# A two-layer recurrent kernel: the body ahead of the first sequence and the body behind the last get an order of work of their own

## The chip, the cores and the metric

The kernel runs on one core of a Trainium2 chip. The core has five engines with instruction queues of their own: TensorE (PE in the profile, with PEld for its weight loads), VectorE (DVE), ScalarE (ACT), GpSimd (POOL) and SyncE (SP), which issues DMAs. They meet only in semaphores. The metric is the device time of the whole program in microseconds; smaller is better.

## The reference

The input is 8 sequences of 1024 tokens of 128 values. Two layers follow, each of the form `x + s * silu(ffn)`, with both branches fed by `xn = layernorm(x)`:

- Layer 0, `s`: `proj = xn @ in_proj_w.T` gives x and a gate z (256 channels each); a causal convolution of 4 taps and silu on x; `x @ x_proj_w.T` gives 64 values for dt and 16 each for B and C; `dt = softplus(dt_low @ dt_proj_w.T + b)`; then the recurrence `h = h * exp(dt*A) + dt * B * x`, `y = sum_n h * C` over 16 states per channel, `y + x * D`, times `silu(z)`, times the output matrix.
- Layer 0, FFN: the 4 best of 16 experts of 32 hidden units by sigmoid score, with the scores normalised.
- Layer 1, `s`: the same kind of recurrence (dt from the full 256 channels, clipped), times silu(z), a layer norm over 256 channels with gain and bias, and the output matrix.
- Layer 1, FFN: the best of 8 experts of 512 hidden units, `relu(x @ w1 + b1) @ w2 + b2`.

## The kernel before

All is float32 except the three bf16 parts that B is split into. Work is cut into **bodies**: `over_bodies` runs `body(g, like)` for like = -1, 0, ..., 16 (some in loops). In body `like` the recurrence of sequence `like` runs as 32 units (2 channel halves x 16 states), beside it the **front** of sequence like+1 (projections, conv, dt, FFN of layer 0), the norm of sequence like+2 (`act_norm`, `pool_norm`) and the **back** of sequence like-1 (`dve_take_y`, transposes yT, output matmuls out0 and out1, addition to x). Body -1 has only a front; body 16 has only a back. Sixteen sequences in this count are 8 in layer 0 and 8 in layer 1.

Each unit k of the recurrence is: ACT makes `decay` (L954), PE spreads a row of B into PSUM (`pe_b`, L920), DVE multiplies it with u (the "inject", L971) and scans (L986), POOL multiplies with C (L993), PE sums by transposes (L938). ACT works three units ahead.

The order on each engine is written out by hand. `FRONT[f]` and `BACK[f]` list (unit, name, bank): at which unit k a matmul group of the front or the back is issued and which of the two side PSUM banks it fills; `S_...` constants give the units of what follows on other engines, `FFN_AT = (12, 2)` puts the FFN tile j (score, turn, values) at units 12+2j to 14+2j. An engine goes through k = 0..31 and within k through a fixed list of functions, so what stands earlier in the list holds back what stands later, even in body -1, where no recurrence paces it. A group waits until its bank's last user has been copied out. The first body used the tables of layer 0 and the last those of layer 1, as every other body.

In body -1, ACT ran: mean and mean of squares of x (L569, L574), reciprocal root by Ln and Exp (L578, L580), xn (L589), the copies of the transposes (L602), conv results (L606) and z (L611), `act_prepare`, silu of x (L670) and z (L676) at unit 13 with a table load before (and one after, L683), the copies of proj (L651, L652), mid (L619), dt (L630, L631) and its softplus (L638 to L641, L659), and the copies of the FFN tiles (L691, L697). At units 28 and 29 it made the statistics of the next x, and then the first decays. In body 16, ACT copied the transposes and made mean and squares of the layer norm over 256 channels (L1118, L1126); `dve_back` made both halves of the output (L1087), then one product with g over all tokens (L1094), POOL one addition (L1105), SP one store.

Of the kernel before, what the change touches and what calls it, by code (L numbers as in the profile page):

```python
# [21 lines left out]
ALU = mybir.AluOpType  # L22
# [7 lines left out]
P = 128  # L30
# [28 lines left out]
def build(nc, T, out):  # L59
    ctx = ExitStack()  # L60
    with ctx:
# [6 lines left out]
        def sem(name):  # L68
# [101 lines left out]
        shift_col = hs[0][:, P:P + CH * P].rearrange("p (c d) -> p c d", c=CH)  # L170
        out_mean = sb("out_mean", [P, TILES])
# [46 lines left out]
        back_step1, back_done = sem("back_step1"), sem("back_done")  # L218
        back_act = sem("back_act")
# [15 lines left out]
        AT = [{n: k for k, n, _ in FRONT[f] + BACK[f]} for f in range(2)]  # L235

        AFTER_B = [{0, 1, 2, 3, 4, 13, 15, 17, 19, 21, 23, 25}, {0, 1, 3, 8, 14, 15, 16, 17, 22, 23}]
        BLOCKS_AFTER_B = {14, 15, 20, 21, 22}
        FIRST_LOGITS, FFN_AT = 11, (12, 2)
# [9 lines left out]
        def plan(like):  # L249

            return 0 if layer_at(like + 1) == 0 else 1
# [4 lines left out]
        def uses(like):  # L256

            b, f = layer_at(like - 1), layer_at(like + 1)
            F = [] if f is None else list(FRONT[f])
            if like == -1:  # L260
                F = [v for v in F if v[1] != "logits"] + [(FIRST_LOGITS, n, j) for k, n, j in F if n == "logits"]
# [69 lines left out]
        def sp_back(sp, like, layer, s, g, k):  # L331
# [4 lines left out]
            if k == S_ADD[plan(like)] + 1:  # L336
# [109 lines left out]
        S_GATE, S_SILU_X = (7, 2), (13, 12)  # L446
        S_SILU_Z, S_MUL, S_ADD = (13, 19), 21, (10, 22)
        S_REST, S_SP, S_U = (19, 23), ((22, 26), (21, 26)), (28, 28)
        MID, LOW, S_LOW = (0, 2 * NS), (2 * NS, 4 * NS), (22, 26)

        def sp_front(sp, B, layer, s, g, q, k):
            if k == AT[layer]["proj1"] + 2:
# [4 lines left out]
        def at(layer, k, names):  # L457

            return [n for n in names if AT[layer][n] == k]

        def logits_step(B, layer):

            return FIRST_LOGITS if B[1] == -1 else AT[layer]["logits"]

# [10 lines left out]
        def pe_front(pe, B, layer, s, g, q, k):  # L475
            for name in at(layer, k, ("tr0", "tr1")):
                n = int(name[2])
                pe.wait_ge(xn_ready, 2 * g + 1 + n)
# [5 lines left out]
            if B[1] != -1:  # L484
                pe_logits(pe, B, layer, k)
# [1031 lines left out]
```

## Time and profile before

| | us |
|---|---|
| median of 3 runs (2310.76 to 2315.41) | 2313.67 |
| the profiled execution | 2313.18 |
| its span (first to last instruction) | 2311.3 |

| engine | busy us | share of span |
|---|---|---|
| PE | 1905.5 | 82% |
| DVE | 2047.5 | 89% |
| ACT | 1527.2 | 66% |
| POOL | 1763.6 | 76% |

The profile of one execution has a row for each instruction or group: when it started, how long it took, what the engine waited for before it. The granted clock is TensorE's, as a share of 2.4 GHz. The first inject of the recurrence starts 94.21 us into the span, and the last scan ends at 2277.3 us.

### The profile page before, as it was taken

The numbers are of one execution on the slowest core, as the hardware profiler recorded it, in microseconds if no ns is written. First come the engines' busy times: TensorE is split into PE (matmuls) and PEld (weight loads), VectorE is DVE, ScalarE is ACT, GpSimd is POOL, SyncE is SP. The second block draws the span as 40 slices with busy tenths as digits, with TensorE's granted clock in tenths as the row PEclk, the third lists the DMA queues.
The fourth block names the chain that finished last, engine by engine and source line by source line (L and its number), as shares of the span: only waits on it lengthen the run. The fifth ranks groups of instructions, "written<-read, shape, count | busy, mean of one in ns | idle before, by whom it ended". The sixth has DMA issues, their size and how long they took to land.

```text
span 2311.3 us, 34384 instructions
## 1 busy us (share of the span) xinstructions
PE 1905.5 (82%) x10872; PEld 1383.9 (60%) x10872; DVE 2047.5 (89%) x1868; ACT 1527.2 (66%) x3026; POOL 1763.6 (76%) x836
## 2 busy tenths in 40 slices
PE   6687888878787888877699897987979989898785
PEld 3454655655565655555376675765767667676664
DVE  3499999999999899998898999998999999998994
ACT  4657574765757575664758768686686876868553
POOL 0469787886969778788967968878687786877864
PEclk9898998989899898989799898998989989899797
DMA  1344444444444444444456656665666665666673
GB/s 45 123 150 148 164 158 148 161 160 155 157 165 155 156 157 155 157 149 160 168 196 231 217 202 218 218 222 191 211 214 215 222 212 194 225 211 215 209 249 100
DMA packets 193981, 414.05 MB, mean 179 GB/s; under 512 B 21312, under 2 KB 105600, under 8 KB 193792
## 3 DMA queue, kind: packets, MB, share of 16 engines
q1 hardware_dynamic: 187744, 402.46, 50.9%
q0 software_dynamic: 4096, 8.40, 1.2%
q8 instruction: 95, 1.56, 0.3%
q10 hardware_dynamic: 1952, 0.87, 0.1%
q14 instruction: 94, 0.77, 0.1%
HBM read 387.14 MB, written 24.51 MB: 178 GB/s over the span
## 4 chain that ended last, share of the span: by engine, by line
PE 37%; issue 20%; POOL 20%; DVE 12%; ACT 9%; DMA 1%; ACTq 0%; POOLq 0%; DVEq 0%; SPq 0%
POOL weighted L993 11%; PE y_ps L938 8%; PE side_ps L493 7%; DVE hs L986 4%; DVE b_ps L971 4%; PE b_ps L920 4%; PE side_ps L392 3%; PE side_ps L500 3%; PE side_ps L382 2%; POOL dt L1034 2%; PE side_ps L1061 1%; PE side_ps L538 1%; PE side_ps L525 1%; POOL u L1025 1%; PE side_ps L561 1%
## 5 line engine op out<-in xcount | busy, mean ns | idle before, releaser
L993 POOL TENSOR_TENSOR weighted<-hs,c_sb 128x1024 f32<-128x1024 f32 x512 | 1235.7, 2418 | 417.6 <-DVE hs L986 342.5
L986 DVE TENSOR_TENSOR_SCAN hs<-decay,b_ps 128x1024 f32<-128x1024 f32 x480 | 1095.9, 2283 | 21.1 <-DVE b_ps L971 0.5
L971 DVE TENSOR_TENSOR b_ps<-u,b_ps 128x1024 f32<-128x1024 f32 x480 | 582.1, 1213 | 94.1 <-PE b_ps L920 60.8
L938 PE MATMUL y_ps<-ident,weighted 128*128 128x128 f32 x4096 | 602.7, 296 | 18.7 <-POOL weighted L993 17.1
L938 PEld LDWEIGHTS y_ps<-ident,weighted 128*128 128x128 f32 x4096 | 532.8, 155 | 101.9 <-POOL weighted L993 29.2
L954 ACT ACTIVATE decay<-dt,A 128x1024 f32<-128x1024 f32 x480 | 548.0, 1145 | 39.0 <-DVE hs L986 36.7
L920 PE MATMUL b_ps<-parts,spread 96*128 96x512 bf16 x960 | 316.6, 414 | 132.3 <-DVE hs L986 121.6
L493 PE MATMUL side_ps<-xnT,conv_mm 128*128 128x512 f32 x512 | 238.8, 610 | 1.5 <-ACT xl L606 0.8
L920 PEld LDWEIGHTS b_ps<-parts,spread 96*128 96x128 bf16 x960 | 85.0, 103 | 227.9 <-DVE hs L986 128.2
L493 PEld LDWEIGHTS side_ps<-xnT,conv_mm 128*128 128x128 f32 x512 | 96.2, 196 | 104.2 <-issue 97.9
L392 PE MATMUL side_ps<-block_xT,expert 128*128 128x128 f32 x960 | 145.7, 301 | 13.0 <-ACT block_y L406 12.4
L606 ACT ACTIVATE xl<-side_ps,conv_b 128x512 f32<-128x512 f32 x64 | 43.9, 686 | 161.1 <-PE side_ps L493 161.1
L392 PEld LDWEIGHTS side_ps<-block_xT,expert 128*128 128x128 f32 x960 | 135.0, 217 | 18.4 <-ACT block_y L406 10.3
L589 ACT ACTIVATE xn<-x_tok,nmr,rstd 128x128 f32<-128x128 f32 x128 | 52.4, 482 | 76.4 <-POOL nmr L596 76.4
L411 ACT ACTIVATE values<-side_ps,expert 128x128 f32<-128x128 f32 x224 | 63.5, 364 | 57.3 <-PE side_ps L392 57.3
L980 DVE TENSOR_TENSOR_SCAN hs<-b_ps,decay 128x1024 f32<-128x1024 f32 x32 | 73.2, 2288 | 27.7 <-POOL decay L897 20.4
L561 PEld LDWEIGHTS side_ps<-values,expert 128*128 128x128 f32 x512 | 71.5, 205 | 37.3 <-ACT expert L691 28.5
L546 PE MATMUL side_ps<-keys,xnT 128*128 128x512 f32 x128 | 72.4, 648 | 23.0 <-ACT dt L631 15.6
L561 PE MATMUL side_ps<-values,expert 128*128 128x128 f32 x512 | 73.9, 291 | 18.7 <-ACT expert L691 18.7
L411 ACT ACTIVATE keys<-side_ps,expert 128x128 f32<-128x128 f32 x256 | 72.7, 366 | 21.6 <-PE side_ps L392 21.2
L404 ACT ACTIVATE block_xT<-side_ps 128x128 f32<-128x128 f32 x120 | 33.1, 276 | 79.2 <-PE side_ps L384 73.3
L382 PE MATMUL side_ps<-expert,keys 128*128 128x128 f32 x512 | 70.6, 283 | 10.6 <-ACT keys L411 10.6
(174 smaller groups left out, 2955.5 us busy)
## 6 DMA issues: line engine op xcount, KB each, us to landing
c_sb<-bc_rows SPq DMA_DIRECT2D x512, 512.0 KB, 3.8
expert<-in_experts SPq DMA_DIRECT2D x120, 578.0 KB, 3.9
decay<-bc_rows SPq DMA_DIRECT2D x32, 512.0 KB, 4.8
block_x<-sorted_x SPq DMA_DIRECT2D x120, 64.0 KB, 3.2
sorted_y<-block_y SPq DMA_DIRECT2D x120, 64.0 KB, 2.0
x_tok<-in_x SPq DMA_DIRECT2D x8, 512.0 KB, 4.5
x_back<-in_x SPq DMA_DIRECT2D x8, 512.0 KB, 5.3
x<-x_back SPq DMA_DIRECT2D x8, 512.0 KB, 3.2
```

The lines of the kernel that those rows point to most:

```text
L382: pe.matmul(bank[:, 0:DM], hidden[n % 2][:, m * P:(m + 1) * P], expert[n % 2][:, FF + m * DM:FF + (m + 1) * DM], start=(m == 0), stop=False)
L392: mm = pe.matmul(bank[:, m * P:(m + 1) * P], expert[i % 2][:, m * P:(m + 1) * P], block_xT[i % 2][:, :], start=True, stop=True)
L411: a = act.activation(hidden[i % 2][:, m * P:(m + 1) * P], bank[:, m * P:(m + 1) * P], ACT.Relu, bias=expert[i % 2][:, 2 * FF + m:2 * FF + ...
L493: mm = pe.matmul(bank[:, :], conv_mm[layer][:, c, tap, :], xnT[:, col:col + HALF], start=(tap == 0), stop=(tap == TAPS - 1))
L561: mm = pe.matmul(bank[:, 0:DM], scoredT[j % 2][:, m * P:(m + 1) * P], values[:, m, :], start=(m == 0), stop=(m == 3))
L920: mm = pe.matmul(b_ps[kb % 2][:, cols], spread[:, n, :], parts[side][:, cols], start=True, stop=True)
L938: mm = pe.matmul(y_ps[:, cols], weighted[third(kr)][:, cols], ident[:, :], is_transpose=True, start=(layer == 1 and n == 0 and j % 4 == 0) ...
L954: act.activation(decay[ka % 4][:, :], dt[p if own else 1 - p][:, c, :], ACT.Exp, scale=A[layer][:, c, n:n + 1]).then_inc(decay_ready, 1)
L971: dve.tensor_tensor(b_ps[k % 2][:, :], u[:, c, :], b_ps[k % 2][:, :], ALU.mult).then_inc(inject_ready, 1)
L980: dve.tensor_tensor_scan(hs[third(k)][:, :], b_ps[k % 2][:, :], pool_inject[:, :], 0.0, ALU.mult, ALU.add)\
L986: dve.tensor_tensor_scan(hs[third(k)][:, :], decay[k % 4][:, :], b_ps[k % 2][:, :], 0.0, ALU.mult, ALU.add)\
L993: pool.tensor_tensor(weighted[third(k)][:, :], hs[third(k)][:, :], c_sb[k % 4][:, :], ALU.mult)\
```

## The change

A third plan (index 2) is added to `FRONT`, `BACK`, `AFTER_B` and the `S_` constants. `plan` returns it for body -1 and body 16, `front_plan` for the front of body -1. In it the conv groups take turns between the banks, proj0 and proj1 stand at units 9 and 10, silu of x at unit 6, z2 and z3 at 11 and 12, dt at 13 to 19, the softplus steps at 16 and 20. The FFN tiles keep their units. In body -1 the z groups are copied by DVE, and their silu moves into ACT's queue at unit 13 of body 0. Both statistics of x in body -1 and before it are made on DVE (`bn_stats`, `bn_aggr`), and DVE makes the second half of the first xn. Pad stores of SP move from unit 24 to 4, the load of the second x from 25 to 20, the first B spread from unit 31 to 24, the preparation steps from 12 to 15 to 8 and 10. In body 16, DVE makes the statistics of the layer norm, and product, addition and store go by halves of the tokens, product and addition both on DVE.

```diff
+            [(0, "tr0", 0), (1, "tr1", 1), (2, "x00", 0), (3, "x01", 1), (4, "x10", 0), (5, "logits", 1), (6, "x11", 0),
+             (7, "z0", 1), (8, "z1", 0), (9, "proj0", 1), (10, "proj1", 0), (11, "z2", 1), (12, "z3", 1),
+             (13, "dt00", 0), (15, "dt01", 0), (17, "dt10", 0), (19, "dt11", 0)],
...
+            [(3, "yT0", 0), (3, "yT1", 1), (4, "yT2", 0), (4, "yT3", 1), (5, "out0", 0), (6, "out1", 1)],
...
-        FIRST_LOGITS, FFN_AT = 11, (12, 2)
+        FFN_AT = (12, 2)
...
-            return 0 if layer_at(like + 1) == 0 else 1
+            return 2 if like in (-1, 2 * SEQS) else 0 if layer_at(like + 1) == 0 else 1
+
+        def front_plan(like):
+            return 2 if like == -1 else layer_at(like + 1)
...
+            if like == 2 * SEQS:
+                if k in (S_ADD[2], S_ADD[2] + 1):
+                    n = k - S_ADD[2]
+                    tiles = slice(4 * n, 4 * n + 4)
+                    sp.wait_ge(back_done, g + 1 + n)
+                    sp.dma_start(rows(x_dst[layer], s)[:, tiles, :], x_back[:, tiles, :]).then_inc(stored, 16)
...
-        S_GATE, S_SILU_X = (7, 2), (13, 12)
-        S_SILU_Z, S_MUL, S_ADD = (13, 19), 21, (10, 22)
-        S_REST, S_SP, S_U = (19, 23), ((22, 26), (21, 26)), (28, 28)
-        MID, LOW, S_LOW = (0, 2 * NS), (2 * NS, 4 * NS), (22, 26)
+        FIRST_LOAD, FIRST_STATS, FIRST_RSTD, FIRST_SHIFT, FIRST_B = 20, 24, 26, 27, 24
+        S_GATE, S_SILU_X = (7, 2, 5), (13, 12, 6)
+        S_SILU_Z, S_MUL, S_ADD = (13, 19, 6), 21, (10, 22, 6)
+        S_REST, S_SP, S_U = (19, 23, 11), ((22, 26), (21, 26), (16, 20)), (28, 28, 21)
+        MID, LOW, S_LOW = (0, 2 * NS), (2 * NS, 4 * NS), (22, 26, 14)
...
-                pe.wait_ge(xn_ready, 2 * g + 1 + n)
+                pe.wait_ge(xn_ready, 2 * g + 2 if B[1] == -1 else 2 * g + 1 + n)
...
+        def dve_first_stats(dve, g):
+            dve.wait_ge(x_in, 16 * (g + 1))
+            for j in range(TILES):
+                i = dve.bn_stats(last_stats[:, j, :], x_tok[:, j, :])
+            i.then_inc(first_step, 1)
+            wait_apart(dve, first_step, 2 * g + 1)
+            for j in range(TILES):
+                i = dve.bn_aggr(last_mv[:, j, :], last_stats[:, j, :])
+            i.then_inc(first_step, 1)
+            wait_apart(dve, first_step, 2 * g + 2)
+            dve.tensor_scalar(minus_mean[:, :], last_mv[:, :, 0], -1.0, None, ALU.mult).then_inc(squares_ready, 1)
+
+        def act_first_rstd(act, g):
+            act.wait_ge(squares_ready, g + 1)
+            act.activation(rstd[:, :], last_mv[:, :, 1], ACT.Ln, bias=eps[:, 0:1]).then_inc(rstd_ready, 1)
+            act.wait_ge(rstd_ready, 2 * g + 1)
+            act.activation(rstd[:, :], rstd[:, :], ACT.Exp, scale=-0.5).then_inc(rstd_ready, 1)
+
+        def dve_first_norm(dve):
+            dve.wait_ge(nmr_ready, 1)
+            for j in range(4, TILES):
+                i = dve.tensor_scalar(xn[:, j, :], x_tok[:, j, :], rstd[:, j:j + 1], nmr[:, j:j + 1], ALU.mult, ALU.add)
+            i.then_inc(xn_ready, 1)
...
+                if like == 0:
+                    for name in ("z1", "z3"):
+                        taken(act, (-1, -1), name)
+                    for n in range(2):
+                        act.activation(zs[0][:, 4 * n:4 * n + 4, :], zs[0][:, 4 * n:4 * n + 4, :], ACT.Silu)
...
+            for name in at(f, k, ("z0", "z1", "z2", "z3")) if B[1] == -1 else []:
+                b = int(name[1])
+                bank, done = take(dve, B, name)
+                dve.tensor_copy(zs[q][:, 2 * b:2 * b + 2, :], bank[:, :].rearrange("p (j d) -> p j d", j=2)).then_inc(done, 1)
...
+            last = B[1] == 2 * SEQS
+            if last and k == 2:
+                dve.wait_ge(y_taken, 2 * g + 2)
+                for j in range(TILES):
+                    i = dve.bn_stats(last_stats[:, j, :], zs[p][:, j, :])
+                i.then_inc(last_step, 1)
+                wait_apart(dve, last_step, 1)
+                for j in range(TILES):
+                    i = dve.bn_aggr(last_mv[:, j, :], last_stats[:, j, :])
+                i.then_inc(last_step, 1)
...
+                if last:
+                    tiles = slice(4 * n, 4 * n + 4)
+                    taken(dve, B, f"out{n}")
+                    dve.wait_ge(g_ready, g + 1)
+                    dve.tensor_tensor(sum_tok[:, tiles, :], sum_tok[:, tiles, :], g_tok[p][:, tiles, :], ALU.mult).then_inc(back_step1, 1)
+                    dve.wait_ge(back_step1, s + 1 + n)
+                    dve.wait_ge(x_back_in, 16 * (g + 1))
+                    dve.tensor_tensor(x_back[:, tiles, :], x_back[:, tiles, :], sum_tok[:, tiles, :], ALU.add).then_inc(back_done, 1)
...
+            if last and k == 4:
+                act.wait_ge(last_step, 2)
+                act.activation(out_r[:, :], last_mv[:, :, 1], ACT.Ln, bias=eps[:, 0:1]).then_inc(back_act, 1)
+                act.wait_ge(back_act, 2 * s + 1)
+                act.activation(out_r[:, :], out_r[:, :], ACT.Exp, scale=-0.5).then_inc(back_act, 1)
...
-                    if like == -1 and k == 24:
+                    if like == -1 and k == 4:
                         zero_padding()
...
-                if k == 12:
+                if k == 8:
                     pe.wait_ge(prep, PREP_PLAIN)
                     spread_taps(1)
                     column_sums(0, [shift_col[:, c, :] for c in range(CH)])
-                if k == 14:
+                if k == 10:
...
-                    pe_b(pe, g, k, like % 2, like)
+                    if like != -1:
+                        pe_b(pe, g, k, like % 2, like)
+                    elif k == FIRST_B:
+                        pe_b(pe, g, UNITS - 1, like % 2, like)
...
-            for k in (E_MEAN, E_RSTD) + E_NORM:
-                act_norm(act, 0, 0, 0, k)
+            act_first_rstd(act, 0)
+            act_norm(act, 0, 0, 0, E_NORM[0])
...
+                        elif k == FIRST_RSTD:
+                            act_first_rstd(act, g + 2)
+                        elif k == FIRST_SHIFT + 1:
+                            act_norm(act, layer, s, g + 2, E_NORM[0])
...
+                    if k == FIRST_STATS:
+                        dve_first_stats(dve, 1)
```

## Rows read from the trace of the kernel before

**Rows 1.** Chain of waits, first body: start us, us, engine and line.
```profile
11.66 3.19 ACT scrap L574 x16
15.74 3.19 ACT xn L589 x8
20.09 11.84 PE side_ps L493 x24
...
86.16 2.33 ACT scrap L569 x16
...
94.21 1.24 DVE b_ps L971
```

**Rows 2.** Timeline of the first body, DVE: start us, us, operation.
```profile
8.50 0.17 DVE L1382 MEMSET wanted<- 128x128 f32 x1
...
43.16 0.70 DVE L727 MAX8 top<-probs 128x8 f32<-128x16 f32 x8
...
45.49 0.29 DVE L740 SCALAR_TENSOR_TENSOR share<-replaced,probs 128x128 f32<-128x128 f32 x1
...
75.66 0.69 DVE L712 SCALAR_TENSOR_TENSOR expert<-side_ps,share 128x512 f32<-128x512 f32 x1 [4.10 <-PE side_ps L546]
```

**Rows 3.** Timeline of the first body, PE.
```profile
32.70 3.70 PE L493 MATMUL side_ps<-xnT,conv_mm 128*128 128x512 f32 x8 [0.78 <-ACT xl L606]
...
39.49 1.93 PE L472 MATMUL side_ps<-sel_w,xnT 128*128 128x16 f32 x16 [0.32 <-ACT zs L611]
...
43.60 2.08 PE L546 MATMUL side_ps<-keys,xnT 128*128 128x512 f32 x2 [0.69 <-ACT zs L611]
45.47 2.61 PE L1202 MATMUL b_ps<-weighted,hs 128*128 128x512 f32 x4
...
57.58 1.93 PE L525 MATMUL side_ps<-xl,x_w 128*96 128x512 f32 x4
```

**Rows 4.** Timeline of the first body, ACT.
```profile
44.86 2.00 ACT L670 ACTIVATE xl<-xl 128x1024 f32<-128x1024 f32 x2
...
70.02 1.07 ACT L638 ACTIVATE sp_e<-x_tok 128x1024 f32<-128x1024 f32 x1
```

**Rows 5.** Timeline of body 0 around its unit 13, ACT and DVE.
```profile
155.05 1.14 ACT L954 ACTIVATE decay<-dt,A 128x1024 f32<-128x1024 f32 x1
...
160.66 1.21 DVE L971 TENSOR_TENSOR b_ps<-u,b_ps 128x1024 f32<-128x1024 f32 x1
```

**Rows 6.** Timeline of the last body, DVE and PE.
```profile
2281.76 1.22 DVE L1040 TENSOR_TENSOR zs<-zs,y_ps 128x1024 f32<-128x1024 f32 x1 [4.49 <-PE y_ps L938]
2299.53 1.13 DVE L1087 SCALAR_TENSOR_TENSOR sum_tok<-side_ps,out_r,bias_out 128x128 f32<-128x128 f32 x4 [16.55 <-PE side_ps L1061]
...
2304.01 1.23 DVE L1094 TENSOR_TENSOR sum_tok<-sum_tok,g_tok 128x1024 f32<-128x1024 f32 x1
...
2295.64 3.78 PE L1061 MATMUL side_ps<-out_w,dt 128*128 128x128 f32 x16 [0.69 <-ACT dt L1111]
```

**Rows 7.** Timeline of the last body, ACT, POOL and SP's queue.
```profile
2295.60 1.28 ACT L682 ACT_TABLE_LOAD   x1
...
2288.63 0.94 POOL L440 DMA_INDIRECT g_tok<-sorted_y,slot_of  x1 [0.30 <-issue]
...
2307.68 0.39 SPq L339 DMA_DIRECT2D out_x<-x_back  x1
```

**Rows 8.** DMA issues of the last 37 us, to landing; then all gathers of the run.
```profile
g_tok<-sorted_y,slot_of POOLq DMA_INDIRECT x8, 2.5
...
L440 POOL DMA_INDIRECT g_tok<-sorted_y,slot_of x64: 940/958/1015, 1306.3 to 2288.6; - x64
```

**Rows 9.** Timeline, first take of y in bodies 0, 5 and 6.
```profile
169.32 1.22 DVE L1040 TENSOR_TENSOR zs<-zs,y_ps 128x1024 f32<-128x1024 f32 x1
...
828.23 1.22 DVE L1040 TENSOR_TENSOR zs<-zs,y_ps 128x1024 f32<-128x1024 f32 x1
...
962.38 1.22 DVE L1040 TENSOR_TENSOR zs<-zs,y_ps 128x1024 f32<-128x1024 f32 x1
```

More of the change, by code:

```diff
@@ L258, in uses @@
             b, f = layer_at(like - 1), layer_at(like + 1)
-            F = [] if f is None else list(FRONT[f])
-            if like == -1:
-                F = [v for v in F if v[1] != "logits"] + [(FIRST_LOGITS, n, j) for k, n, j in F if n == "logits"]
+            F = [] if f is None else list(FRONT[front_plan(like)])
             U = [(k, 0, n, j) for k, n, j in (BLOCK if layer_at(like) == 1 else [])] \
@@ L483, in pe_front @@
             w = in_w if layer == 0 else side_w
-            if B[1] != -1:
-                pe_logits(pe, B, layer, k)
-            for name in at(layer, k, ("x00", "x01", "x10", "x11")):
+            pe_logits(pe, B, layer, k)
+            for name in at(f, k, ("x00", "x01", "x10", "x11")):
                 c, t = int(name[1]), int(name[2])
@@ L518, in pe_front @@
                 mm.then_inc(done, 1)
-            for name in at(layer, k, ("proj0", "proj1")):
+            for name in at(f, k, ("proj0", "proj1")):
                 t = int(name[4])
@@ L527, in pe_front @@
                 mm.then_inc(done, 1)
-            for name in at(layer, k, ("dt00", "dt01", "dt10", "dt11")):
+            for name in at(f, k, ("dt00", "dt01", "dt10", "dt11")):
                 c, t = int(name[2]), int(name[3])
@@ L602, in act_front @@
                 act.activation(xnT[:, TAPS + n * HALF:TAPS + (n + 1) * HALF], bank[:, :], ACT.Copy).then_inc(done, 1)
-            for name in at(layer, k, ("x00", "x01", "x10", "x11")):
+            for name in at(f, k, ("x00", "x01", "x10", "x11")):
                 c, t = int(name[1]), int(name[2])
@@ L607, in act_front @@
                                bias=conv_b[layer][:, c:c + 1]).then_inc(done, 1)
-            for name in at(layer, k, ("z0", "z1", "z2", "z3")):
+            for name in at(f, k, ("z0", "z1", "z2", "z3")) if B[1] != -1 else []:
                 b = int(name[1])
@@ L641, in act_front @@
                     act.activation(sp_e[c], sp_e[c], ACT.Ln, bias=1.0).then_inc(high_ln, 1)
-            for name in at(layer, k, ("proj0", "proj1")):
+            for name in at(f, k, ("proj0", "proj1")):
                 t = int(name[4])
@@ L1089, in dve_back @@
                 i.then_inc(done, 1)
-            if layer == 1 and k == S_MUL:
+                if last:
[6 more added lines that the diff above has]
+                    dve.tensor_tensor(x_back[:, tiles, :], x_back[:, tiles, :], sum_tok[:, tiles, :], ALU.add).then_inc(back_done, 1)
+            if layer == 1 and k == S_MUL and not last:
                 taken(dve, B, "out0")
@@ L1111, in act_back @@
                 act.activation(dt[p][:, c, t * HALF:(t + 1) * HALF], bank[:, :], ACT.Copy).then_inc(done, 1)
-            if layer == 1 and k in (3, 4):
+            last = B[1] == 2 * SEQS
+            if layer == 1 and k in (3, 4) and not last:
                 if k == 3:
@@ L1119, in act_back @@
                 i.then_inc(out_mean_ready, 1)
-            if layer == 1 and k in (5, 6):
+            if layer == 1 and k in (5, 6) and not last:
                 if k == 5:
@@ L1127, in act_back @@
                 i.then_inc(out_squares_ready, 1)
-            if layer == 1 and k == 7:
+            if last and k == 4:
[3 more added lines that the diff above has]
+                act.activation(out_r[:, :], out_r[:, :], ACT.Exp, scale=-0.5).then_inc(back_act, 1)
+            if layer == 1 and k == 7 and not last:
                 act.wait_ge(out_squares_ready, 2 * s + 2)
@@ L1189, in body @@
                         sp_front(sp, (g, like), layer, s, g + 1, (like + 1) % 2, k)
-                    if like + 2 < 2 * SEQS and k == E_LOAD:
+                    if like + 2 < 2 * SEQS and k == (E_LOAD if like != -1 else FIRST_LOAD):
                         layer, s = local(g + 2, like + 2)
```

88 lines of the change are left out of this document (48 added, 40 removed).

## The prediction

> **What bounds the kernel now.** I read the busy shares first (DVE 89%, no other above 82%), then the timeline of each engine in the first and last bodies, then the chain of waits. From 94.21 to 2277.3 us the recurrence runs and DVE sets the pace; the change leaves bodies 1 to 15 as they are. What it can shorten are the two ends, where DVE mostly waits: 94.2 us ahead of the first inject and 34 us behind the last scan. In the first, the chain [rows 1] goes through ACT's statistics and xn, the conv matmuls of PE, the FFN tiles, ACT's second statistics and the first decay. The tiles paced themselves: score by PE, product by DVE, turn by PE, copy by ACT, values by PE, all over two banks that the dt groups share, with about 4.8 us from tile to tile beside dt (4.10 idle and 0.69 busy [rows 2]). At the end, the chain goes through ACT's statistics, to the output matmuls at 2295.64, DVE's three steps, a POOL addition and a store [rows 6, 7].
>
> **Prices of what is new.** No row shows bn_stats or bn_aggr. Nearest are DVE's 0.29 for 128x128 and 1.22 for 128x1024 [rows 2, 6]: 1.04 ns per column over some 0.16 us, of which about 0.07 overlaps when instructions follow each other without a wait. So 0.22 for a bn_stats over 128 columns, 0.36 over 256, and 0.09 for a bn_aggr as for a MAX8 (0.70 for eight [rows 2]). Below, 8 bn_stats can't well take less than eight MAX8, 0.7 us; above, ACT's way (mean and squares, 2.33 + 3.19 [rows 1]) bounds the set at 5.5. I take 3.1 us for eight bn_stats, eight bn_aggr, two small copies and the negation, since the 0.29 row is nearest. A z copy on DVE is 0.69 like the other 128x512 with a PSUM input [rows 2]. For PE I take 0.44 for a record of 512 columns (3.5 for the eight of a warm conv group, between 11.84 / 3 and 3.70 with its wait [rows 1, 3]) and in proportion for z; for ACT 0.6 for 512 columns, from 1.0 for 1024 [rows 4].
>
> **The head, step by step.** (1) DVE ends its memsets at 8.7 [rows 2]; x has landed. Statistics to 11.8; the conv weights (1.4 us) and its four xn follow to 14.4. ACT's Ln and Exp 0.5, POOL's product 0.25, four xn 1.6 (3.19 for eight [rows 1]): 14.4 too. (2) From the first transposes to the first conv matmul take 2.2: 16.7, against 20.09 [rows 1]. 3.4 us are won; 2.5 if all four bn prices are 0.9 higher. (3) Three conv groups 11.84 [rows 1] to 28.6, logits 1.93 [rows 3], x11 3.5 (its 3.70 row includes a half cold start [rows 3]): 34.0, against 36.4. The logits in front of x11 cost 1.9 on this path, and two bank waits go (0.78 [rows 3]). (4) ACT's copy 0.75, table load 1.28 [rows 7], silu of x 2.0 [rows 4]: ready at 38.0. PE has z0 and z1 (2.0), the second spread 2.6 [rows 3] and column sums (0.6, an estimate for four short records) in its queue and comes at 38.6; that is the later one. (5) proj0 and proj1, 1.8 each (1.93 with drain [rows 3]), to 42.2; ACT's two copies of 0.6 each behind proj1 end at 43.4. The second column sums wait for no one: DVE finished the gain steps behind its z copies at 41.4. 0.7: PE at 42.9. (6) z2, DVE's copy, z3 in the same bank: 1.0 + 0.8 + 1.0 = 2.8. Here DVE does what ACT did, and z3 waits for it. Score0 starts at 45.7, against 43.6 before: it is later, but no proj group and no z silu stand between the tiles any more.
> (7) The tiles. Tiles 0 to 4 carry dt and softplus. Walking two banks and the queues of PE, DVE and ACT: score1 49.9, score2 54.2 (dt01 ahead of it), score3 59.1 (ACT's first softplus, three of 1.0 [rows 4], holds back a values copy), score4 63.6, score5 68.0 (second softplus). POOL makes u ahead of the second softplus sum now, so ACT waits 0.7 for that at 70.2. Then without dt: score6 70.95, score7 74.9. DVE's second statistics (3.1) stand between product 6 and product 7: product 7 ends at 77.6 instead of 76.6. Turn7, its copy, values7 and its copy: 80.3. (8) ACT: four xn 1.6, first decay 1.1 [rows 5]: 83.0. The inject starts at 83.1, against 94.21 [rows 1]: **11.1 us** earlier. DVE, the B spread (72 us) and the second dt (75.7) are then long ready. The statistics of 2.33 + 3.19 + 0.5 on ACT just ahead of the decay are most of it: they lie beside tile 7 now.
> SP moves: the 30 pad stores (14 us of issue) go from ahead of the x load to the time of the conv, when SP has nothing else; the row store behind proj1 and the load of x at 64 are then free, and four C loads follow it. x is needed at 74. Cover is 5 us; without it the statistics and tile 7 would wait.
>
> **Body 0.** Two silus of z (2.0 [rows 4]) are added to ACT's stretch between table loads. Hidden if ACT's lead holds: decay 16 is made at 155.05 and used at 160.66 [rows 5], 4.5 us of slack after its end. But the copy of tile 0's turn is behind the silu on ACT, the values matmuls wait for it on PE, and the next B spreads are behind those: these may come late for an inject. Between 0 and 2.0; I take **+0.5**, since decay keeps its slack and a spread is issued about a unit ahead. Nothing is won by the earlier xn there: conv x00 of body 0 stands behind a B spread that waits for scan 1.
>
> **The tail.** Take of y ends at 2283.0 [rows 6]. DVE's statistics 3.6 + copies 0.3: 2287.0. PE's four transpose groups take turns over two banks (4 records each, 1.1 at the low clock with the drain, from 3.78 for 16 [rows 6]; copies beside): all copied at 2287.9. ACT's Ln and Exp to 2288.4. out0 takes 3.78 at the low clock [rows 6], half of it at the high one: done at 2291.1 at the latest, and its 1.13 on DVE ends by 2292.3. Now g is late. The last gather is issued at 2288.63 [rows 7] and lands after 2.5 [rows 8]: 2291.1. Table load 1.28 and silu 1.06 [rows 7] come behind it on ACT (before, they lay there unseen, because ACT reached them at 2295.60): g is ready at 2293.5. Product and addition of a half, 0.66 each: 2294.9. The second half 1.13 + 0.66 + 0.66 and 0.1 of gaps: 2297.45. The old store went from 2307.68 to the span's end in 3.6 [rows 7]; half the bytes, between 2.5 (a 64 KB gather [rows 8]) and 3.6, I take 3.0: 2300.5, so **10.8 us** less. If the table load is issued ahead of the wait for the gathers it is 1.3 more; if the statistics on DVE cost 3 us more, 0.3 less is won, since g covers 2.7 of it (ACT reaches the gathers' wait at 2288.4, they land at 2291.1).
>
> A rule that speaks against it: gathers and DVE. The statistics now run on DVE while POOL issues five of the eight gathers that have become the bound. The trace has 64 gather issues of 940 to 1015 ns [rows 8], with DVE scans beside the others: at most 0.07 each, five times: 0.4 us. The Trainium skill ("GPSIMD Engine Reference", "Key points") says that GpSimd shares its SBUF interfaces with VectorE and is in contention with instructions that read two SBUF inputs or run in a two-port mode. By the rule the last gather is later and the tail gives 10.4; by the 0.94 row 10.8.
>
> **Sum.** -11.1 + 0.5 - 10.8 = -21.4 on the span of 2311.3, and so 2291.8 for the profiled execution (2313.18). The median of the runs shown is 0.5 above that: **2292.3 us**.
>
> **The rivals.**
> A. The tiles don't get denser. If from score0 at 45.7 to the last copy the old 42.2 us pass (43.6 to 85.9), the ACT statistics alone are won behind them: the inject comes 7.9 later than worked out, at 91: 2300.2. For it: the tile loop is a chain through three engines, and dt and softplus are still in it. Against it: proj twice and their copies (3 us each) and the wait for the z silu have left it. In part, half of it, 2296. Chance of 2296 to 2302: 0.13.
> B. The end is bound otherwise: gathers seen late (landings reach beyond 2.5 when DMA is busy), out_r late because bn_stats is dear. 1 to 3 us: 2293.3 to 2295.3, inside the range.
> C. More is won: table load ahead of the wait (1.3), a high clock already in the first conv group (11.84 less three times 3.5 is 1.3 [rows 1]), tiles without dt at a still shorter step: 2287 to 2289. Chance 0.13.
> D. Slower than before. The middle is not the same to the clock: body for body, layer 0 takes 131.8 on the mean of five and 134.15 in the next ((828.23-169.32)/5; 962.38-828.23 [rows 9]). The code is one; what differs can only be its timing against clock and DMA. If the shifted start put all 16 bodies into the dear phase: 16 x 2.3 = 37 us lost for 21.4 won, 2329. It decides from 10 such bodies on. Against it: three runs lie within 4.7 us, so phases average out. Chance 0.02; a part of it, 3 to 8 us lost, 0.08.
> E. The change does not do what it says: z copies sit behind the gate steps of DVE and PE waits there. The gate took from the end of the logits, 41.4 [rows 3], to the share at 45.49 [rows 2] and six short steps, 5.7 us in all: in the walk 30.5 to 36.2. So z0's copy ends at 36.8, and its bank is wanted at 38.6: 1.8 us of cover. Were they 3 us longer, 1.2 lost: inside the range.
>
> **How the numbers follow.** My forecast (2288.5 to 2296) 0.64, C 0.13, A 0.13, D in part 0.08, D whole 0.02. For 8 in 10, the range goes from 2287 to 2300. About 0.2% (4.6 us) is what a measurement of this kernel can tell from no change. All cases but D whole lie at least 9 us under 2313.67, save a sum of A and D: faster 0.95, same 0.03, slower 0.02.
>
> **What would show it.** First inject near 83 (A: 88 or later). First conv matmul at 16.7 (20 if the statistics brought nothing). Score0 near 45.7, and DVE's second statistics ending before 77. ACT from the last values copy to decay in under 3 us. From the take of y in body 0 to that in body 15, as before within 4 us (D: more). The table load of the last body starting at 2291 minus what the head won, right behind the last gather, and 17.5 us from the end of the last take of y to the end of the span (28.3 before). It is wrong if the first inject comes after 89 or the tail takes over 21 us.

## The result

| | before | after |
|---|---|---|
| median of 4 runs, us | 2312.64 (2310.76 to 2315.41) | 2284.93 (2279.21 to 2293.31) |
| ratio of the runs | | 0.9887, 95% interval 0.9863 to 0.9911 |
| span of the profiled execution, us | 2311.3 | 2277.4 |

The forecast was 2292.3, with a range from 2287 to 2300. The direction was right, but the median is 7.4 us under the forecast and 2.1 us below the range. A second set of six runs of the same kernel (e1 below) had a median of 2287.05. All ten lie between 2278.9 and 2294.0, with a mean of 2286.5 and a standard deviation of 6.1. The kernel before, run beside every experiment and as e9, lay between 2304.2 and 2318.7 (53 runs, mean 2311.2). The mean gain is therefore 24.7 us, give or take 4 (twice 6.1/sqrt(10)), where 21.4 were forecast. The median of all ten, 2287.05, would lie just inside the range.

The profiled execution is one of the fastest. Its span is 33.9 us shorter, and that splits into three stretches. They are bounded by the first inject, the first take of y (in body 0) and the last one:

| stretch | before | after | difference | forecast |
|---|---|---|---|---|
| start to first inject | 94.21 | 80.97 | -13.2 | -11.1 |
| first inject to first take | 75.1 | 76.35 | +1.2 | +0.5 |
| first to last take ("the middle") | 2112.4 | 2102.9 | -9.5 | 0 |
| end of last take to end | 28.3 | 15.95 | -12.35 | -10.8 |

### The profile page after: what moved, and what is told of

Same layout as the page of the kernel before. It is cut to its first block, busy times and chain, and to the rows that moved or that the text cites. A ratio compares the mean times of both kernels' runs of the same rounds, so it can differ in the third digit from the quotient of the medians.

```text
span 2277.4 us, 34349 instructions
## 1 busy us (share of the span) xinstructions
PE 1897.5 (83%) x10872; PEld 1375.7 (60%) x10872; DVE 2068.7 (91%) x1934; ACT 1504.2 (66%) x2922; POOL 1762.7 (77%) x835
## 4 chain that ended last, share of the span: by engine, by line
PE 35%; issue 19%; POOL 19%; DVE 13%; ACT 10%; POOLq 0%; DVEq 0%; ACTq 0%; DMA 0%
POOL weighted L1042 11%; PE y_ps L987 8%; PE side_ps L507 6%; DVE hs L1035 5%; DVE b_ps L1020 4%; PE b_ps L969 4%; PE side_ps L405 3%; PE side_ps L395 2%; PE side_ps L514 2%; POOL dt L1084 2%; ACT decay L1003 1%; PE side_ps L1111 1%; PE side_ps L550 1%; PE side_ps L397 1%; POOL decay L946 1%
## 5 line engine op out<-in xcount | busy, mean ns | idle before, releaser
L1020 DVE TENSOR_TENSOR b_ps<-u,b_ps 128x1024 f32<-128x1024 f32 x480 | 581.7, 1212 | 80.3 <-PE b_ps L969 50.6
L987 PE MATMUL y_ps<-ident,weighted 128*128 128x128 f32 x4096 | 594.5, 293 | 16.5 <-POOL weighted L1042 14.7
L987 PEld LDWEIGHTS y_ps<-ident,weighted 128*128 128x128 f32 x4096 | 524.6, 153 | 98.7 <-POOL weighted L1042 26.0
L1003 ACT ACTIVATE decay<-dt,A 128x1024 f32<-128x1024 f32 x480 | 548.0, 1145 | 38.6 <-DVE hs L1035 37.6
L507 PE MATMUL side_ps<-xnT,conv_mm 128*128 128x512 f32 x512 | 243.9, 621 | 0.9 <-ACT dt L1179 0.7
L573 PEld LDWEIGHTS side_ps<-values,expert 128*128 128x128 f32 x512 | 70.9, 203 | 36.9 <-ACT expert L735 28.3
L946 POOL TENSOR_TENSOR decay<-u,decay 128x1024 f32<-128x1024 f32 x32 | 75.7, 2364 | 0.2 <-DMA decay<-bc_rows 0.2
```

The costliest lines, as they stand in the source:

```text
L507: mm = pe.matmul(bank[:, :], conv_mm[layer][:, c, tap, :], xnT[:, col:col + HALF], start=(tap == 0), stop=(tap == TAPS - 1))
L573: mm = pe.matmul(bank[:, 0:DM], scoredT[j % 2][:, m * P:(m + 1) * P], values[:, m, :], start=(m == 0), stop=(m == 3))
L946: pool.tensor_tensor(pool_inject[:, :], u[:, c, :], pool_inject[:, :], ALU.mult).then_inc(pool_inject_ready, 1)
L987: mm = pe.matmul(y_ps[:, cols], weighted[third(kr)][:, cols], ident[:, :], is_transpose=True, start=(layer == 1 and n == 0 and j % 4 == 0) ...
L1003: act.activation(decay[ka % 4][:, :], dt[p if own else 1 - p][:, c, :], ACT.Exp, scale=A[layer][:, c, n:n + 1]).then_inc(decay_ready, 1)
L1020: dve.tensor_tensor(b_ps[k % 2][:, :], u[:, c, :], b_ps[k % 2][:, :], ALU.mult).then_inc(inject_ready, 1)
```

## The profile after

DVE in the first body (start us, us, operation, idle before and its releaser):

```profile
8.83 1.64 DVE L582 BATCH_NORM_STATS2 last_stats<-x_tok 128x6 f32<-128x128 f32 x8
10.51 0.15 DVE L307 COPY idle<-idle 128x1 f32<-128x1 f32 x1
10.58 0.63 DVE L586 BATCH_NORM_AGGREGATE last_mv<-last_stats 128x2 f32<-128x6 f32 x8
...
44.86 0.69 DVE L756 SCALAR_TENSOR_TENSOR expert<-side_ps,share 128x512 f32<-128x512 f32 x1 [0.24 <-PE side_ps L558]
...
72.10 1.64 DVE L582 BATCH_NORM_STATS2 last_stats<-x_tok 128x6 f32<-128x128 f32 x8
...
80.97 1.23 DVE L1020 TENSOR_TENSOR b_ps<-u,b_ps 128x1024 f32<-128x1024 f32 x1 [5.64 <-issue]
```

PE in the same body (the counterpart of [rows 3]):

```profile
15.69 11.92 PE L507 MATMUL side_ps<-xnT,conv_mm 128*128 128x512 f32 x24 [0.17 <-DVE hs L1425]
27.45 1.85 PE L486 MATMUL side_ps<-sel_w,xnT 128*128 128x16 f32 x16
29.15 3.68 PE L507 MATMUL side_ps<-xnT,conv_mm 128*128 128x512 f32 x8
32.67 2.07 PE L514 MATMUL side_ps<-in_w,xnT 128*128 128x256 f32 x8
34.58 1.88 PE L1276 MATMUL b_ps<-weighted,hs 128*128 128x512 f32 x4
36.29 0.61 PE L1282 MATMUL b_ps<-out_w,hs 128*128 128x128 f32 x4
36.92 3.67 PE L537 MATMUL side_ps<-xl,x_w 128*96 128x512 f32 x8
```

Read both against the walk of the prediction. Eight bn_stats take 1.64 and eight bn_aggr 0.63, so the set ends at 11.5 (11.8 in the walk). The first conv matmul starts at 15.69 (16.7). The second spread takes 1.88 at the high clock, where the walk took the 2.61 of a stretch partly at the low one [rows 3], so proj0 starts at 36.92 (38.6). PE waited 0.2 us for ACT's silu just before it, so ACT was the later of the two there, and not PE as in the walk. Score0 starts at 43.73 on PE, and DVE takes it at 44.86. From there on the tiles keep the step of the walk. The first inject is at 80.97 instead of 83.1.

The last body, on DVE, and then on ACT (the counterparts of [rows 6] and [rows 7]):

```profile
2260.23 1.22 DVE L1090 TENSOR_TENSOR zs<-zs,y_ps 128x1024 f32<-128x1024 f32 x1 [4.48 <-PE y_ps L987]
2261.49 2.71 DVE L1122 BATCH_NORM_STATS2 last_stats<-zs 128x6 f32<-128x256 f32 x8
...
2267.33 1.13 DVE L1147 SCALAR_TENSOR_TENSOR sum_tok<-side_ps,out_r,bias_out 128x128 f32<-128x128 f32 x4 [2.40 <-PE side_ps L1111]
2270.74 0.69 DVE L1154 TENSOR_TENSOR sum_tok<-sum_tok,g_tok 128x512 f32<-128x512 f32 x1 [2.28 <-ACT g_tok L726]
...
2273.96 0.69 DVE L1157 TENSOR_TENSOR x_back<-x_back,sum_tok 128x512 f32<-128x512 f32 x1
```

```profile
2265.83 0.21 ACT L1201 ACTIVATE out_r<-out_r 128x8 f32<-128x8 f32 x1
2266.05 1.28 ACT L726 ACT_TABLE_LOAD   x1
2269.58 1.06 ACT L726 ACTIVATE g_tok<-g_tok 128x1024 f32<-128x1024 f32 x1 [2.25 <-DMA g_tok<-sorted_y,slot_of]
```

The new bound is seen as forecast: DVE waits 2.28 us for g, and ACT waits for the gathers. But the table load runs ahead of that wait, right behind Exp, and ends at 2267.33, 2.25 us before ACT can go on. From the last add's end (2274.65) to the end of the span are 2.75 us, where I took 3.0.

## The experiments

A remark on reading them: the total of one run scatters by several us, so small terms are read from the stretches of the profiles, and totals only as means over 4 to 12 runs.

**e1, the changed kernel again.** No edit.

> The changed kernel once more, nothing altered. Its four runs lay at 2279.2, 2279.3, 2290.6 and 2293.3, and in the profiled one the middle (first take of y in body 0 to the last take) was 9.5 us shorter than before (2102.9 against 2112.4), though no instruction of bodies 1 to 15 differs. Theory 1, scatter: the middle varies from execution to execution by 10 us and more and has nothing to do with the edits; then the new runs fall between 2279 and 2293 again, and the new profile shows a middle that may be anything from 2102 to 2114, while head (first inject at 81.0 within 0.2) and tail (15.95 us from the end of the last take to the end of the span, within 0.3) repeat. Theory 2, the shifted start: the middle is shorter by 9 us for good; then it repeats at 2103 within 2 us, and the total at 2279.

Measured: 2278.9 to 2294.0, median 2287.05. In its profile (span 2288.3) the first inject is at 82.16, the stretch to the first take 77.95, the middle 2110.05, the tail 16.9. The middle is 7 us longer than in the first profile of the same program, so theory 2 falls: the 9.5 us do not come with the change for good. Head and tail repeated less well than expected, too. In the head, products 1 and 2 of the FFN tiles came 5.0 and 5.5 us behind their predecessors (4.4 in the first profile). In the tail, PE's last transposes ahead of the take of y took 1.09 us and not 1.97, so that the last take ended 0.9 us earlier against the gathers. From the issue of the first gather to the end of the span are 19.2 us here and 19.1 there.

**e2, the head alone.** Body 16 as before:

```diff
-            return 2 if like in (-1, 2 * SEQS) else 0 if layer_at(like + 1) == 0 else 1
+            return 2 if like == -1 else 0 if layer_at(like + 1) == 0 else 1
...
-            last = B[1] == 2 * SEQS
+            last = False
```

> Only the first body's part of the change; body 16 as before. By the two profiles the head gives 13.2 us to the first inject and loses 1.2 of it in body 0, so 12.0; tail 28.3 us as before. Theory 1 (scatter of the middle): 12 us under the kernel before on the mean, about 2300.6, with a wider spread than it. Theory 2 (the shifted start shortens the middle): 21 us under it, 2291, as the start is shifted just as in the whole change.

Measured: median 2299.86 against 2309.36 for the kernel before (ratio 0.9947, 0.9927 to 0.9968); means 2299.6 and 2310.5, so 11 us. First inject 81.87, stretch to the first take 78.3, middle 2112.1, tail 28.4. That speaks for theory 1: the head is worth 9 to 12 us (12.3 less 3.2 in this profile, 13.2 less 1.2 in the first), and this profile's middle is as long as before in spite of the shifted start.

**e3, the tail alone.** Kernel before, with `BACK[2]`, `last` and the stores by halves, and

```diff
-            return 0 if layer_at(like + 1) == 0 else 1
+            return 2 if like == 2 * SEQS else 0 if layer_at(like + 1) == 0 else 1
```

> Only the last body's part; body -1 as before. First inject at 94.2, last take to end 16.0 us instead of 28.3: 12.3 us under the kernel before, 2300.3. Both theories give that, if the middle stays at 2112; if the middle comes out near 2103 here too, the start was not its cause (theory 2 falls).

Measured: median 2295.84 against 2309.36 (ratio 0.9931, 0.9912 to 0.995); means 2295.7 and 2310.5, 14.8 us. First inject 94.02, middle 2111.8, last take to end 15.99. The profile gives the 12.3 expected; the 2.5 more in the means are within what six runs can tell. The two parts add up to 26 in the means, the whole gives 24.7.

**e4, without the moved silus.**

```diff
-                    for n in range(2):
-                        act.activation(zs[0][:, 4 * n:4 * n + 4, :], zs[0][:, 4 * n:4 * n + 4, :], ACT.Silu)
```

> The changed kernel without the two silus of z that were moved into body 0 (the output is not the reference's: z of sequence 0 enters without silu). If the moved silus cost what the trace suggests (DVE waited 0.2 us for a decay behind them), the stretch from the first inject to the first take of y in body 0 is 76.1 instead of 76.35; if they cost the 0.5 that I forecast, 75.85; if body 0's whole loss of 1.2 us is theirs, 75.1. In the total it can't be told from scatter.

Measured: first inject to first take 75.86. The waits of DVE in that stretch, the changed kernel again (e1) first, with the two injects behind the silus, then e4 (engine and line, for whom it waited, total, times, longest):

```profile
DVE b_ps L1020 <- PE b_ps L969: 4.3, 3, 2.0
...
DVE b_ps L1020 <- ACT decay L1003: 1.6, 1, 1.6
...
149.68 1.23 DVE L1020 TENSOR_TENSOR b_ps<-u,b_ps 128x1024 f32<-128x1024 f32 x1 [1.20 <-PE b_ps L969]
154.87 1.23 DVE L1020 TENSOR_TENSOR b_ps<-u,b_ps 128x1024 f32<-128x1024 f32 x1 [1.63 <-ACT decay L1003]
```

```profile
DVE b_ps L1018 <- issue: 5.6, 1, 5.6
DVE b_ps L1018 <- PE b_ps L967: 4.1, 2, 3.0
DVE hs L1027 <- POOL decay L944: 2.7, 2, 1.4
```

Two waits are behind the silus and absent without them. One is for a decay: 0.2, 1.6 and 1.1 us in the first profile, e1 and e2. The other is for a B spread, as the prediction feared: 0, 1.2 and 0.7. ACT's silus thus cost 0.2, 2.8 and 1.8 us, 1.6 on the mean, where 0.5 was forecast from a possible 0 to 2.0. That 75.86 is just 0.5 under the first profile's 76.35 does not bear out the 0.5, since the wait for PE's spread at unit 4, which has another cause (e5), differs as well. The mean total of five runs was 5.8 us under e1's; that is more than the trace of body 0 explains, and it stays open between scatter and a further effect.

**e5, PE kept busy at the start of body 0.**

```diff
+            def keep(n):
+                for _ in range(n):
+                    pe.transpose(y_ps[:, 0:P], ident[:, :], ident[:, :])
...
+                    if (like, k) in KEEP:
+                        keep(KEEP[(like, k)])
                     pe_y(pe, g, k, like % 2, like)
...
+        KEEP = {(-1, 31): 10, (0, 0): 22, (0, 1): 8}
```

> The changed kernel plus 40 transposes of the identity into y_ps (not yet in use), 10 at unit 31 of body -1, 22 at unit 0 and 8 at unit 1 of body 0, where PE stood idle. Theory: body 0 lost about 1 us against before because conv x00 runs wholly at the low clock (5.94 us, before 5.03) and the B spread behind it is late (DVE waited 3.1, 2.0 and 3.4 us in three runs, 2.2 before). With PE kept busy, the granted clock stays high from 80 to 94 us, x00 takes 3.5 to 3.9, the wait goes to under 1.2, and the stretch from first inject to first take falls from 76.4 to 78.3 to about 74. Rival: the clock falls all the same, since three short bursts with waits between are not enough; then nothing changes, and the stretch stays at 76 to 78. In total 2 to 3 us under the changed kernel, which only the mean over rounds can show.

Measured: first inject 81.11, stretch to the first take 74.98, median 2276.72 (ratio 0.986, 0.9838 to 0.9881). The busy times by stretch, of the changed kernel and then of e5 (PE, PEld, DVE, ACT, POOL, granted clock, DMA share, GB/s):

```profile
82.00:84.00 2.00, 0.00 (x0) 0.00 (x0) 1.97 (x2) 2.00 (x4) 0.00 (x0) 0.50 0.00 0
84.00:86.00 2.00, 1.43 (x5) 0.91 (x6) 1.97 (x3) 2.00 (x4) 1.40 (x1) 0.50 0.00 0
...
90.00:92.00 2.00, 2.00 (x3) 0.72 (x3) 2.00 (x2) 0.00 (x0) 2.00 (x2) 0.50 0.27 98
92.00:94.00 2.00, 2.00 (x4) 0.86 (x3) 1.97 (x2) 0.00 (x0) 2.00 (x2) 0.61 0.42 166
```

```profile
82.00:84.00 2.00, 1.09 (x10) 0.85 (x8) 1.97 (x2) 2.00 (x5) 0.00 (x0) 1.00 0.00 0
84.00:86.00 2.00, 1.29 (x10) 0.95 (x11) 1.97 (x3) 2.00 (x4) 1.27 (x1) 1.00 0.00 0
...
90.00:92.00 2.00, 2.00 (x6) 0.84 (x5) 2.00 (x2) 0.00 (x0) 2.00 (x2) 1.00 0.21 33
```

And what became of the conv group, the changed kernel and then e5, on PE and at DVE's inject of unit 4:

```profile
88.85 5.94 PE L507 MATMUL side_ps<-xnT,conv_mm 128*128 128x512 f32 x8
...
97.99 1.23 DVE L1020 TENSOR_TENSOR b_ps<-u,b_ps 128x1024 f32<-128x1024 f32 x1 [3.13 <-PE b_ps L969]
```

```profile
88.60 3.60 PE L508 MATMUL side_ps<-xnT,conv_mm 128*128 128x512 f32 x8
...
95.40 1.23 DVE L1021 TENSOR_TENSOR b_ps<-u,b_ps 128x1024 f32<-128x1024 f32 x1 [0.41 <-PE b_ps L970]
```

The clock did what the theory says. Wholly at the high level (2.4 GHz) the group takes 3.60 us; in the changed kernel it takes 5.94, at the low level (1.2 GHz) until 93 us and at the high one by 94. At unit 4, 2.7 of DVE's 3.13 us are gone. In the changed kernel PE was busy 2.9 of the 8 us from 80 to 88, all at a granted clock of 0.50; with the transposes it was busy 5.05, all at 1.00. The Trainium skill ("TensorE: Matmul & The Clock Gate", "What's actually happening") says that the throttled state is the default and that activity releases it. The trace agrees. The stretch of 74.98 compares with 76.35, 77.95 and 78.3 in the first profile, e1 and e2; about 74 was expected, and 1.5 us of waits behind the silus are still in it. The means are 2278.4 for five runs of e5 and 2286.5 for ten of the changed kernel. Of these 8.1 us the trace of body 0 explains 1.4 to 3.3; the rest is within twice the error of the difference (6.3), and no cause of it is shown.

**e6, half the gathers of the last body.**

```diff
+            few = isinstance(back, int) and back == SEQS - 1
-            if back is not None and B_GATHER <= k < B_GATHER + TILES // 2:
+            if back is not None and B_GATHER <= k < B_GATHER + TILES // (4 if few else 2):
...
-                act.wait_ge(gathered, 16 * TILES * (g - SEQS))
+                act.wait_ge(gathered, 16 * TILES * (g - SEQS) - (64 if like == 2 * SEQS else 0))
```

> The changed kernel, but the last body gathers only 4 of the 8 tiles of g and waits for as many (the output is not the reference's for 512 tokens of the last sequence). If the last gather bounds the tail (DVE waited 2.28 us for g), g is there 2.3 us or more before its use, the wait of 2.28 goes, and last take to end falls from 16.0 to 13.7. If something else stands right behind (DVE waits 2.4 for out0), not more than that, though the gathers end 5.0 earlier. If the gathers did not bound it: 16.0.

Measured: last take to end 14.77. DVE's waits behind its statistics:

```profile
2271.35 1.12 DVE L1148 SCALAR_TENSOR_TENSOR sum_tok<-side_ps,out_r,bias_out 128x128 f32<-128x128 f32 x4 [3.44 <-PE side_ps L1112]
2272.51 0.69 DVE L1155 TENSOR_TENSOR sum_tok<-sum_tok,g_tok 128x512 f32<-128x512 f32 x1
```

The wait for g is gone, so the gathers did bound the tail. It is 14.77 and not 13.7, because the wait for out0 was 3.44 here and 2.40 in the changed kernel: out0 stands right behind. That wait is not of the edit's making. It was 3.30 in e1, with all gathers. In e1 and e6 the granted clock was 1.00 only for about the last us ahead of DVE's first step on out0 (from 2277 and 2271), and in the first profile for 2.3 us (from 2265).

**e7, the second statistics on ACT.** In the changed kernel, `dve_first_stats(dve, 1)` is left out, and at unit 28 ACT does

```diff
+            for j in range(TILES):
+                i = act.activation(scrap[:, j * DM:(j + 1) * DM], x_tok[:, j, :], ACT.Copy, scale=-1.0 / DM, accum_out=minus_mean[:, j:j + 1])
...
+            for j in range(TILES):
+                i = act.activation(scrap[:, j * DM:(j + 1) * DM], x_tok[:, j, :], ACT.Square, bias=minus_mean[:, j:j + 1],
+                                   accum_out=squares[:, j:j + 1])
```

> The changed kernel, but the statistics of the second x are made on ACT again (mean, then mean of squares, 16 operations each with their reads), behind the last values copy and ahead of xn, and not on DVE. By the rows of before they take 2.33 + 3.08 + 0.5 us, and POOL's hop 0.3: the first inject moves from 81.0 to 87.2, less about 0.9 for what tile 7 gains when DVE's product is not behind the statistics: 86.0 to 87.2. If the tile order gave the head, it moves by under 3.

Measured: first inject 87.47, 6.5 later and 0.3 past the top of what was expected. Median 2293.53.

```profile
87.47 1.23 DVE L1037 TENSOR_TENSOR b_ps<-u,b_ps 128x1024 f32<-128x1024 f32 x1 [12.84 <-ACT decay L1020]
```

So half of the head's 13.2 us is this one move, off ACT's queue just ahead of the decays. The 0.9 to be deducted for tile 7 does not exist. Product 7 did start 0.7 us later with the statistics on DVE (74.65 against 73.94), but values7 was copied at 78.03 against 77.98, so they hid whole beside tile 7. With that, step (7)'s one us is refuted.

**e8, z copies on ACT.**

```diff
-            for name in at(f, k, ("z0", "z1", "z2", "z3")) if B[1] != -1 else []:
+            for name in at(f, k, ("z0", "z1", "z2", "z3")):
```

and none on DVE.

> The changed kernel, but ACT copies the z groups of body -1, as before. In ACT's queue z0 and z1 are then behind silu of x and the second table load (38.2), and proj0, which takes z0's bank, starts at 38.8 and not at 36.9: first inject 1.9 later, 82.9 to 83.5. If the copies' place is hidden (the tiles pace the rest), 81.0 to 81.5.

Measured: first inject 84.61, 3.6 later (of the changed kernel's 80.97; 2.4 to 2.7 later than in e1 and e2). PE:

```profile
39.07 5.34 PE L537 MATMUL side_ps<-xl,x_w 128*96 128x512 f32 x8 [2.02 <-ACT zs L650]
```

The bank wait of 2.02 is what I expected; the other 1.7 is the same group at 5.34 us and not 3.67 behind the idle stretch (granted clock 0.50 from 40 to 42, and 1.00 there in the changed kernel). 82.9 to 83.5 was expected, without this second part. A wait on PE was paid twice: once as a wait, and once in slower matmuls behind it.

**e9, the kernel before again.** No edit.

> The kernel before, unaltered, for a second profile of it and for its own scatter. Profiles without the new head had a middle (first take of y in body 0 to last take) of 2112.4 and 2111.8; with it 2101.0 to 2112.1. If the middle is only scatter, this profile may show anything from 2105 to 2118, and the mean total, less head and tail, gives the same middle as the runs of the changed kernel within 3 us. If the new head shortens the middle, it is at 2111 to 2113 again, and the means differ by 5 or more. First inject at 94.2 within 1, tail 28.3 within 0.3.

Measured: 2307.2 to 2318.3, median 2311.2 (ratio to its neighbour 1.0008). First inject 94.18, stretch 75.35, tail 28.28, and the middle 2106.4, which is 6.1 us shorter than in the profile shown ahead of the prediction. First and last take of y:

```profile
169.53 1.22 DVE L1040 TENSOR_TENSOR zs<-zs,y_ps 128x1024 f32<-128x1024 f32 x1
...
2275.90 1.22 DVE L1040 TENSOR_TENSOR zs<-zs,y_ps 128x1024 f32<-128x1024 f32 x1 [4.48 <-PE y_ps L938]
```

Eleven profiles by now give 2101 to 2112 for the middle, in both kinds of kernel. From the mean totals: before 2311.2, less 1.9 around the span, 169.4 to the first take and 29.5 from the last take's start to the end, leaves 2110.4; after 2286.5, less 1.9, 158.7 (mean of the two) and 17.6, leaves 2108.3. The difference of 2 is within the error. The same working, with each kernel's own stretches, gives 2106.6 for all 44 runs of kernels with the new head and 2110.2 for the 59 without it. That is 3.6 apart, and twice the error of the two means is 1.7. So some 2 to 4 us of the gain may lie in the middle after all, though not the 9.5 of the first profile; what would bring them is not shown.

**e10, filler and half of the silu.** e5, and

```diff
+                if like == -1:
+                    for name in ("z0", "z1"):
+                        taken(act, B, name)
+                    act.activation(zs[0][:, 0:4, :], zs[0][:, 0:4, :], ACT.Silu)
...
-                    for n in range(2):
-                        act.activation(zs[0][:, 4 * n:4 * n + 4, :], zs[0][:, 4 * n:4 * n + 4, :], ACT.Silu)
+                    act.activation(zs[0][:, 4:8, :], zs[0][:, 4:8, :], ACT.Silu)
```

> The changed kernel with the 40 filling transposes of e5, and the silu of the first half of z (z0, z1) back in body -1, right behind silu of x in the same table load; the second half stays in body 0. Theory: ACT's copy of proj0 waits 0.3 to 0.5 longer in body -1, and the wait of DVE for a decay behind the silus in body 0 (1.1 us in e5) goes to 0.1 or less: first inject 81.4 to 81.6, first inject to first take 74.0, in sum 0.5 to 0.8 under e5. Rival: the spread that was late in e5 (0.4) stays late, since PE's own queue makes it so; then the sum is as in e5.

Measured: first inject 81.13, stretch to first take 74.34, in sum 0.6 under e5 as expected; but DVE still waited 0.9 us for a decay, where 0.1 or less was expected: half of the silus taken out won only 0.2 of it. What went was the late spread (0.4), so the rival falls. Median 2279.05 and mean 2280.1 for six runs: in the total e5 and e10 can't be told apart. The means of both are 6 to 8 us under that of the changed kernel (2286.5), just clear of twice the error.

## Why the prediction was right or wrong

**Right in mechanism, for the two ends.** They gave at least most of the gain. Head and tail alone are worth 9 to 12 and 12 to 15 us (e2, e3). The second statistics on ACT were the largest item of the head (e7: 6.5 us). The z copies on DVE are worth 2.4 to 3.6 us and PE did not wait for them ahead of proj0 (0.2 us there, for ACT's silu). In the tail the gathers became the bound, with out0 behind them (e6).

**Terms that were mis-sized.**
- Step (1) and (2): 16.7 for the first conv matmul was 15.69. 0.3 by bn_stats and bn_aggr at 0.205 and 0.08 us each, the rest by transposes that overlap their copies: 1.0.
- Step (4): the second spread was priced at 2.6 from a row half at the low clock, and took 1.88. 0.7.
- Step (7): DVE's second statistics would push tile 7 by one us; e7 shows 0.05.
- Together the head was 2.1 too small in the profiled execution, and 0.9 in that of e1.
- Three slips in the working are smaller. The terms of step (4) for PE add up to 39.2 and not to 38.6. 3.5 us for a warm conv group is not between 3.95 and 3.70 as said; it took 3.60 to 3.68. In rival A, 45.7 + 42.2 is 7.6 and not 7.9 behind the walk's 80.3.
- Body 0: +0.5 was forecast and 1.2, 2.9 and 3.2 came (76.35, 77.95, 78.3 against 75.1). The silus gave 0.2, 2.8 and 1.8 of it (e4). The wait at unit 4, for the spread behind the conv group, gave 0.9, -0.2 and 1.2 (3.13, 2.01 and 3.42 against 2.22). The prediction had no term for it: it asked only whether the group would start earlier, not at which clock it would run (e5). Body 0 takes back what more the head won.
- Tail: 10.8 was forecast, 12.35 came. The table load is issued ahead of the wait for the gathers: 1.3. The prediction named this case, but its sum took the other. The cheaper end of the store is 0.25.
- The gather rule. The gathers took 0.94 to 0.95 us in the last body beside DVE's statistics, as they did without them [rows 7, 8], so the 0.4 us set down for contention did not come. The Trainium skill ("GPSIMD Engine Reference", "Key points") names DVE instructions with two SBUF inputs or in a 2-port mode; no run shows whether bn_stats is one of them.

With the sizes found, the sum is -12.5 (first injects at 81.0, 82.2 and 81.9) + 2.4 - 12.35 = -22.4. The forecast's -21.4 is so near it partly by luck, as the errors have both signs. The mean gain is 24.7 plus or minus 4.

**What failed.** The step that put the median out of the range is that the middle stands in the sum with 0 and, by rival D, next to no spread: "three runs lie within 4.7 us, so phases average out". They do not. The middle, which no edit touches, moves from execution to execution in the profiles: from 2106.4 to 2112.4 in kernels without the new head, from 2101.0 to 2112.1 in those with it, and the four first runs of the changed kernel alone spread over 14 us. Of the 7.4 us between forecast and median, 2.4 are the base: the median of three runs was 2313.67, and the mean of 53 is 2311.2. The mis-sized terms above are 1.0. Another 2.3 is what the mean of the ten runs has beyond that, and 1.6 is that the first four happened to lie below the ten. The range had to hold this scatter on top of the costs, and on both sides; the rival looked at it only as a loss. What differs can be seen in one body of the two profiles. DVE's waits and the busy rows of body 2, kernel before:

```profile
DVE hs L980 <- POOL decay L897: 3.2, 3, 1.3
DVE b_ps L971 <- PE b_ps L920: 2.9, 5, 1.1
DVE b_ps L971 <- ACT decay L954: 1.9, 1, 1.9
...
301.80:434.90 133.10, 108.29 (x594) 76.27 (x593) 123.01 (x109) 82.07 (x135) 106.74 (x47) 0.90 0.46 156
```

and of the same body after:

```profile
DVE hs L1029 <- POOL decay L946: 3.3, 3, 1.3
DVE b_ps L1020 <- PE b_ps L969: 1.3, 2, 1.1
DVE b_ps L1020 <- ACT decay L1003: 0.7, 1, 0.7
...
288.70:418.20 129.50, 104.92 (x593) 73.84 (x593) 122.74 (x110) 81.90 (x135) 106.79 (x47) 0.92 0.47 160
```

DVE, ACT and POOL are busy for the same time. PE is busy 3.4 us less for the same matmuls (594 and 593 records), at a granted clock of 0.92 and not 0.90, and DVE waits 1.6 less for spreads and 1.2 less for a decay.

TensorE's granted clock is one candidate. Of the ten executions of the changed kernel, the four with a mean clock of 0.903 or 0.904 took 2290.6 to 2294.0 us, the one with 0.907 took 2290.1, and the five with 0.909 or 0.912 took 2278.9 to 2284.0. In the kernel before the tie is loose: 2306.7 and 2317.2 both come with 0.905. No run set the clock in the middle, so this is argued and not shown. DVE itself is another candidate. One small copy in the gate of layer 1 comes eight times in a run, before (first line) and after (duration in ns, least, median, most):

```profile
L767 DVE COPY wanted<-top x8: 175/176/3044, 1030.4 to 2026.2; 128x8 f32<-128x8 f32 x8
L811 DVE COPY wanted<-top x8: 175/2950/3075, 1012.2 to 2004.3; 128x8 f32<-128x8 f32 x8
```

In the twelve profiles one (e8) to six (the first one after) of the eight take over 2 us, and DVE's busy time in the middle goes from 1945 to 1958 us. Here it runs against the short middle: two were long before and six after. So several parts scatter, in both directions, and which of them makes a middle short or long stays open.

## What to carry to other kernels

Ahead of the first and behind the last unit of a pipeline the bounding engine has nothing to do but wait: give these two bodies an order of their own, and look there first for work that sits in one engine's queue just ahead of what all wait for. Where an untouched part of a kernel scatters by 10 us between executions, a range for a change at its ends must hold that scatter too, and three runs do not show it. A wait put on TensorE was paid a second time in the slower matmuls behind it (e8), and cheap filler matmuls in its gaps won that back (e5).

## What was not expected of the hardware

- Eight bn_stats on DVE take 1.64 us over 128 columns and 2.71 over 256, eight bn_aggr 0.63. ACT needs 2.33 + 3.08 us for the same statistics over 128 columns.
- A group of 8 conv matmuls takes 3.60 us at a granted clock of 1.00, and 5.94 where the clock was 0.50 for most of it; two proj groups take 5.34 behind an idle stretch and 3.67 without.
- ACT's table load ran while the activation behind it still waited for a DMA: 2266.05 for a gather that ACT still awaited until 2269.58.
- The same 128x8 copy on DVE takes 0.18 us or about 3, at the same place of the program, from one execution to the next.
- One program's executions differ by 14 to 15 us of 2300 (0.6%) in either kernel (2304.2 to 2318.7 before, 2278.9 to 2294.0 after).
